# A vision-transformer tower on one core: squares and their spread, tile order, projection parts, and scores ahead

## The diff under test

ScalarE takes all 18 squares. TensorE multiplies a fixed 0/1 matrix by the table of sums, and VectorE picks three sums (and a column for epsilon) for each token and adds them; the masks for this are built on VectorE between the patch steps, and the zeroing of two buffers goes from GpSimd to ScalarE. Embedding ends with tiles 1, 2, 0 instead of 0, 1, 2, and the norm goes in that order with GpSimd's powers in two groups. The transposes of the layer norm put the image outside. The projection is in three parts: tokens 0 to 21; tokens 22 to 35 of images 0 to 7; and those of images 8 to 15, whose outputs stand around the first scores. The ring holds four units. The low half of w1 is computed before GpSimd's first product instead of between the products, and its rounding on ScalarE is earlier. The spare transposes are 15, 2, 2, 3, 28 and, new, 6 ahead of the first probabilities, in place of 16, 2, 2, 4 and 22.

```diff
-RING = 3
+RING = 4
...
-PART = ((0, 22), (22, N))
+PART = (((0, 22), (0, B)), ((22, N), (0, B // 2)), ((22, N), (B // 2, B)))
...
-DVE_SQ = 3
-R1_GROUPS = ((0, 2), (2, 5))
+NSUM = C * G + 1
+MASKS = 22
...
-XT_BANK, R1_BANK, EMB_BANK = (0, 1), 2, (3, 4, 5, 6, 7)
-LN1_BANK, QK_BANK = (0, 1, 5, 6, 7), (2, 3, 4, 5, 6, 7)
+XT_BANK, R1_BANK, EMB_BANK = (0, 1), (2, 1), (3, 4, 5, 6, 7)
+LN1_BANK, QK_BANK = (0, 1, 5, 0, 1), (2, 3, 6, 7, 4, 5, 0, 1, 2, 3, 6, 7)
...
-WARM_BANK, WARM_UP, WARM_START, WARM_GAP, WARM_NORM = 2, 16, 2, 4, 22
+WARM_BANK, WARM_UP, WARM_START, WARM_GAP, WARM_NORM, WARM_PROBS = 2, 15, 2, 3, 28, 6
...
-            pool.wait_ge(consts, 6)
...
-            for g, group in enumerate(R1_GROUPS):
-                cols = slice(*group)
-                pool.wait_ge(ms1_ready, 1)
+            pool.wait_ge(consts, 3)
+            def inverse_rms(g):
+                cols = slice(*GROUPS1[g])
+                pool.wait_ge(ms1_ready, g + 1)
                 nc.gpsimd.tensor_tensor(r1[:, cols], ms1[:, cols], neg_half[:, cols], ALU.pow).then_inc(r1_ready, 1)
+            inverse_rms(0)
...
-                pool.wait_ge(y_ready, t + 1)
+                pool.wait_ge(y_ready, {1: 1, 2: 2, 3: 4}[t])
...
             scaled(2)
+            inverse_rms(1)
+            inverse_std(0, GROUPS1[0], 1)
             scaled(3)
-            inverse_std(0, GROUPS1[0], 1)
             inverse_std(0, GROUPS1[1], 2)
...
             pool.wait_ge(w1_high, 2)
+            for i in range(W1_STEPS):
+                low_w1(i)
...
-                if 1 <= u <= W1_STEPS:
-                    low_w1(u - 1)
             for i, group in enumerate(GROUPS2):
                 inverse_std(1, group, len(GROUPS1) + i + 1)
...
             embed(KT - 3, 3)
             pe.wait_ge(xt_ready, 2 * (KT - 1))
+            embed(KT - 2, 1)
+            embed(KT - 2, 2)
+            pe.wait_ge(xt_ready, 2 * KT)
+            for t in (1, 2):
+                embed(KT - 1, t).then_inc(emb_ps, 1)
             embed(KT - 2, 0)
-            embed(KT - 2, 1)
-            pe.wait_ge(diag_ready, 2)
-            pe.wait_ge(consts, 3)
-            pe.wait_ge(masks, 12)
-            for t in range(NT):
-                last = nc.tensor.matmul(bank[R1_BANK][:, t:t + 1],
-                                        ss_diag[:, TN[t]:TN[t] + P // B, :].rearrange("p n b -> p (n b)"),
-                                        ones[:], start=True, stop=True)
-            last.then_inc(r1_ps, 1)
-            pe.wait_ge(xt_ready, 2 * KT)
             embed(KT - 1, 0).then_inc(emb_ps, 1)
-            embed(KT - 1, 1).then_inc(emb_ps, 1)
-            for t in range(2, NT):
+            def token_sums(g):
+                for t in range(*GROUPS1[g]):
+                    last = nc.tensor.matmul(bank[R1_BANK[g]][:, t * NSUM:(t + 1) * NSUM],
+                                            of_bh[:, TN[t]:TN[t] + P // B, :].rearrange("p n b -> p (n b)"),
+                                            ss3[:], start=True, stop=True)
+                last.then_inc(r1_ps, 1)
+            pe.wait_ge(ss_ready, C * G + 1)
+            pe.wait_ge(masks, MASKS)
+            token_sums(0)
+            for t in range(3, NT):
                 if t == NT - 1:
                     embed(KT - 3, t)
                 embed(KT - 2, t)
                 embed(KT - 1, t).then_inc(emb_ps, 1)
+                if t == 3:
+                    token_sums(1)
             pe.wait_ge(ms1_ready, 1)
             keep_warm(WARM_NORM)
             def transpose_ln1(t):
                 pe.wait_ge(xn_ready, t + 1)
                 for k in range(2):
                     last = nc.tensor.transpose(bank[LN1_BANK[t]][0:EH, k * ROWS[t]:(k + 1) * ROWS[t]],
-                                               xn[0:ROWS[t], t, k * EH:(k + 1) * EH], ident[0:ROWS[t], 0:ROWS[t]])
+                                               xn[0:ROWS[t], t, k * EH:(k + 1) * EH], to_bn[ROWS[t]][:])
                 last.then_inc(ln1_ps, 1)
-            def project(part):
-                n0, n1 = PART[part]
-                for s in range(4):
-                    o = 4 * part + s
-                    if o >= len(QK_BANK):
-                        pe.wait_ge(q_ready, o - len(QK_BANK) + 1)
+            def project(part, outs):
+                (n0, n1), (b0, b1) = PART[part]
+                for s in outs:
                     for k in range(2):
                         last = nc.tensor.matmul(
-                            bank[QK_BANK[o % len(QK_BANK)]][0:QR, 0:B * (n1 - n0)],
+                            bank[QK_BANK[4 * part + s]][0:QR, 0:(b1 - b0) * (n1 - n0)],
                             wqk[:, k, 2 * s:2 * s + 2, :].rearrange("r g f -> r (g f)")[:, 0:QR],
-                            xnT[:, k, :, n0:n1], start=(k == 0), stop=(k == 1))
+                            xnT[:, k, b0:b1, n0:n1], start=(k == 0), stop=(k == 1))
                     last.then_inc(qk_ps, 1)
             for t in range(3):
                 transpose_ln1(t)
             pe.wait_ge(xnT_ready, 3)
             pe.wait_ge(wqk_in, 32)
-            pe.wait_ge(consts, 6)
-            project(0)
+            pe.wait_ge(consts, 3)
+            project(0, (0, 1))
             for t in range(3, NT):
                 transpose_ln1(t)
+            project(0, (2, 3))
             pe.wait_ge(xnT_ready, NT)
-            project(1)
+            project(1, range(4))
             def scores(u):
-                pe.wait_ge(q_ready, 4)
-                pe.wait_ge(k_ready, 6)
-                pe.wait_ge(kd_ready, 2)
+                ch = u * UNIT // (B // 2)
+                pe.wait_ge(q_ready, 2 * (ch + 2))
+                pe.wait_ge(k_ready, 3 * (ch + 2))
+                pe.wait_ge(kd_ready, ch + 2)
...
+                if u == 0:
+                    pe.wait_ge(k_ready, 9)
+                    pe.wait_ge(kd_ready, 3)
+                    keep_warm(WARM_PROBS, PT_BANK[0])
                 pe.wait_ge(p_ready, u + 1)
                 if u >= 2:
                     pe.wait_ge(pT_ready, u - 1)
@@ -502,6 +515,8 @@
                 pe.wait_ge(pT_ready, u + 1)
                 pe.wait_ge(kp_ready, 2 * (u + 1))
+                if u == 0:
+                    pe.wait_ge(q_ready, 6)
...
+            pe.wait_ge(q_ready, 2)
+            project(2, (0, 1))
             scores(0)
             scores(1)
             keys(0)
-            scores(2)
+            project(2, (2, 3))
+            for u in range(2, RING):
+                scores(u)
             probs(0)
             for u in range(NU):
...
-            nc.scalar.activation(k_bd[:, 1].rearrange("r b g j -> r (b g j)"),
-                                 ident[0:QR, 0:1].broadcast_to([QR, B * 2 * HPAD]), ACT.Copy, scale=0.0) \
-                .then_inc(kz_ready, 1)
+            zero = ident[:, 1:2]
+            for p in range(2):
+                nc.scalar.activation(k_bd[:, p].rearrange("r b g j -> r (b g j)"),
+                                     zero[0:QR, :].broadcast_to([QR, B * 2 * HPAD]), ACT.Copy, scale=0.0) \
+                    .then_inc(kz_ready, 1)
             patches = x_sb.rearrange("p c (r w f) -> p c w r f", r=PATCH, w=G)
-            n = 1
             for c in range(C):
                 act.wait_ge(x_in[2 * c], 16)
                 act.wait_ge(x_in[2 * c + 1], 16)
-                for w in range(G - (DVE_SQ if c == C - 1 else 0)):
-                    act.wait_ge(ss_ready, n)
+                for w in range(G):
+                    act.wait_ge(ss_ready, c * G + w + 1)
                     nc.scalar.activation(squares[:], patches[:, c, w], ACT.Square,
-                                         accum_out=ss3[:, c, w:w + 1]).then_inc(ss_ready, 1)
-                    n += 1
-            act.wait_ge(masks, 12)
-            for t in range(NT):
-                act.wait_ge(y_ready, t + 1)
-                if t >= 1:
-                    act.wait_ge(ms2_ready, t)
+                                         accum_out=ss3[:, c * G + w:c * G + w + 1]).then_inc(ss_ready, 1)
+                if c == 0:
+                    nc.scalar.activation(p_sb[:].rearrange("r u k j -> r (u k j)"),
+                                         zero[0:SP, :].broadcast_to([SP, RING * 8 * HPAD]), ACT.Copy, scale=0.0) \
+                        .then_inc(kz_ready, 1)
+            def round_w1(k):
+                nc.scalar.activation(w1_hi[0:EH + 1 - k, k, :], w1[0:EH + 1 - k, k, :], ACT.Copy).then_inc(w1_high, 1)
+            act.wait_ge(masks, MASKS)
+            for i, t in enumerate((1, 2, 0, 3, 4)):
+                act.wait_ge(y_ready, i + 1)
+                if i >= 1:
+                    act.wait_ge(ms2_ready, i)
                 nc.scalar.activation(y_sq[0:ROWS[t], :], y[0:ROWS[t], t, :], ACT.Square,
                                      accum_out=ms2[0:ROWS[t], t:t + 1]).then_inc(ms2_ready, 1)
+                if i == 2:
+                    act.wait_ge(w1_in, 32)
+                    round_w1(0)
             act.wait_ge(xr_ready, KT)
```

(159 more changed lines are left out.)

9 lines of the change are left out of this document (3 added, 6 removed).

## The program it belongs to

```python
def tok(x, g1, Wp, bp, g2):                      # x: (16, 3, 96, 96)
    p = patches of 16 x 16 x 3                   # (16, 36, 768)
    y = p * rsqrt(mean(p * p) + 1e-4) * g1
    y = y @ Wp + bp                              # (16, 36, 192)
    return y * rsqrt(mean(y * y) + 1e-4) * g2

def attn(x, w_qkv, w_out):                       # 12 heads of 16
    q, k, v = split(x @ w_qkv)                   # v is not used
    w = softmax(einsum('binh,bjnh->bijn', q, k) * 192 ** -0.5, axis=2)
    return einsum('bijn,bjnh->binh', w, k) @ w_out

def ffn(x):                                      # tokens 6..35; tokens 0..5 by gated pairs of experts
    return gelu(x @ W1 + b1) @ W2 + b2

h = tok(x)
h = h + attn(layernorm(h))
h = h + ffn(layernorm(h))
```

## Baseline

| | |
|---|---|
| median of 3 runs | 108.91 us (106.34, 108.91, 108.91) |
| the profiled execution's own time | 106.41 us |
| its span | 104.6 us |
| PE busy | 89.3 us (85%) |
| DVE busy | 57.8 us (55%) |
| ACT busy | 44.8 us (43%) |
| POOL busy | 27.9 us (27%) |
| chain that ended last | PE 67%, DVE 17%, POOL 5%, issue 5%, ACT 3% |

### Profiler output for the unedited kernel

How to read it: one execution, slowest core, us unless ns; L and a number is a source line. 1 busy time by engine, 2 the same in 40 slices (tenths; PEclk the granted TensorE clock), 3 DMA queues, 4 the chain that set the end, 5 groups by cost and what they waited for, 6 DMA issues and landing times.

```text
span 104.6 us, 1786 instructions
## 1 busy us (share of the span) xinstructions
PE 89.3 (85%) x618; PEld 76.4 (73%) x618; DVE 57.8 (55%) x169; ACT 44.8 (43%) x123; POOL 27.9 (27%) x53
## 2 busy tenths in 40 slices
PE   4939999899469787779999998598999999999960
PEld 4829997899336486669999997494346887779950
DVE  4987278939668443963446892369896330122120
ACT  5774592005350295443546999602276424100000
POOL 7800000055539600084325552022740000000000
PEclk9995899999999999975558999999999999999998
DMA  2999930536999999999100000000000000000120
GB/s 22 280 295 236 238 58 0 156 102 104 274 236 244 235 220 253 336 327 318 44 0 0 0 3 6 0 0 0 0 0 9 0 0 0 0 6 28 48 65 28
DMA packets 11541, 10.91 MB, mean 104 GB/s; under 512 B 3590, under 2 KB 9542, under 8 KB 11532
## 3 DMA queue, kind: packets, MB, share of 16 engines
q1 hardware_dynamic: 11260, 10.79, 41.4%
q10 hardware_dynamic: 272, 0.00, 0.1%
HBM read 10.35 MB, written 0.44 MB: 103 GB/s over the span
## 4 chain that ended last, share of the span: by engine, by line
PE 67%; DVE 17%; POOL 5%; issue 5%; ACT 3%; DVEq 0%; POOLq 0%; ACTq 0%
PE bank L448 8%; PE bank L592 8%; PE bank L657 7%; PE bank L509 7%; PE bank L474 6%; PE bank L382 5%; PE bank L496 4%; PE bank L536 3%; DVE to_hb L787 3%; PE bank L375 3%; PE bank L486 3%; PE bank L570 3%; ACT x_buf L696 2%; PE bank L638 2%; PE bank L644 2%
## 5 line engine op out<-in xcount | busy, mean ns | idle before, releaser
L382 PE MATMUL bank<-wp_g,xT_buf 128*128 128x192 f32 (+1 forms) x60 | 11.8, 347 | 0.0
L382 PEld LDWEIGHTS bank<-wp_g,xT_buf 128*128 128x128 f32 (+1 forms) x60 | 10.4, 196 | 0.0
L342 POOL TENSOR_TENSOR p_sb<-s_sub,e_inv 108x288 f32<-108x288 f32 x8 | 5.3, 668 | 17.8 <-DVE e_inv L986 17.8
L448 PE MATMUL bank<-x_buf,oT 96*112 96x352 f32 (+1 forms) x32 | 8.3, 411 | 1.8 <-ACT x_buf L696 1.8
L474 PE MATMUL bank<-k_bd,xr_buf 112*108 112x72 f32 x64 | 8.9, 297 | 0.6 <-DVE k_bd L1005 0.6
L474 PEld LDWEIGHTS bank<-k_bd,xr_buf 112*108 112x108 f32 x64 | 8.6, 217 | 1.1 <-issue 1.1
L509 PE MATMUL bank<-pT,kp 100*96 100x108 f32 x64 | 8.8, 289 | 0.2 <-issue 0.2
L363 PE MATMUL bank<-ident 128*128 128x128 f32 x46 | 7.6, 326 | 1.5 <-POOL ones L286 1.5
L448 PEld LDWEIGHTS bank<-x_buf,oT 96*112 96x112 f32 x32 | 5.5, 176 | 4.1 <-ACT x_buf L696 2.3
L509 PEld LDWEIGHTS bank<-pT,kp 100*96 100x96 f32 x64 | 8.0, 193 | 0.4 <-issue 0.4
L680 ACT ACTIVATE squares<-x_buf 96x256 f32<-96x256 f32 x15 | 6.2, 417 | 4.3 <-DMA x_buf<-in_x_dram 3.8
(11 more groups left out here) (126 smaller groups left out, 180.8 us busy)
## 6 DMA issues: line engine op xcount, KB each, us to landing
a<-in_L_ffn_A_W_dram SPq DMA_DIRECT2D x10, 576.0 KB, 10.6
x_buf<-in_x_dram SPq DMA_DIRECT2D x6, 288.0 KB, 6.6
wp_g<-in_L_tok_Wp_dram SPq DMA_DIRECT2D x2, 288.0 KB, 5.7
x_buf<-in_L_ffn_moe_W_dram SPq DMA_DIRECT2D x1, 576.0 KB
w<-in_L_ffn_moe_W_dram SPq DMA_DIRECT2D x1, 576.0 KB, 8.0
oT<-in_L_attn_w_qkv_dram SPq DMA_DIRECT2D x2, 144.0 KB, 7.0
out_dram<-xn SPq DMA_DIRECT2D x3, 96.0 KB
wo<-in_L_attn_w_out_dram SPq DMA_DIRECT2D x6, 24.0 KB
```

The costliest lines, as they stand in the source:

```text
L382: return nc.tensor.matmul(bank[EMB_BANK[t]][0:ROWS[t], 0:E], xT[:, kt, TN[t] * B:TN[t + 1] * B], wp_g[:, (kt % 2) * C + kt // 2, :], start ...
L448: last = nc.tensor.matmul(bank[QK_BANK[o % len(QK_BANK)]][0:QR, 0:B * (n1 - n0)], wqk[:, k, 2 * s:2 * s + 2, :].rearrange("r g f -> r (g f ...
```

## Forecast, written ahead of the run

One chain through norms, projection and first softmax, then TensorE, was taken to set the pace. From 106.41 us, 2.5 us, 3 us and some drift gave 101, set at 101.3 us for the higher median; range 98.3 to 105.5 us.

## Timing with the edit

The edit saved 5.6% of the run time.

The changed kernel takes 100.31 us (median of 4 runs, 99.86 to 100.85). The kernel before, with one more run beside it, takes 107.62 us (106.27 to 108.91). The ratio is 0.9438, with a 95% interval of 0.9357 to 0.9519: faster by 5.6%, where the medians of all runs lie 6.8% apart. The profiled executions stand at 106.41 us and 100.36 us, their spans at 104.6 and 98.2 us.

A forecast was written before the change was run, and what follows sets the result against it.

The forecast's parts named there:

- the matmuls and transposes put into the gap keep the clock: Attention, TensorE's idle time from 44 to 45 us: new matmuls, a fourth unit of scores and six spare transposes fill it.
- The worth of the clock: Attention: some 9.5 us at half speed shrink by up to 4.5 us; 70% of that, 3 us, taken as likeliest.
- The norm: GpSimd's product for tile 3 no longer stands ahead of the power that the chain waits for: 0.6 us earlier.
- The scores 3.1 to 3.5 us earlier: Start of the first scores, from the earlier norm, the closed gap in the projection and the part moved behind them.
- The warning that the clock may fall elsewhere: The strongest way to the other side: the clock drops for 10 us in the feed-forward part, costing 5 us.
- Half of the second part: Projection: of the second part's 3.29 us, half moves behind the first scores, 1.6 us.
- The gap of 1.26 us between the parts: Projection: transposes and ScalarE's copies between the first and second part now run under the first part.
- The first product 2.5 us earlier: Attention's first product: the earlier scores less VectorE's added copies leave about 2.5 us, against a start at 44.33 us before.
- The 0.8 us for two more copies of q: Ahead of the attention's first sums: VectorE has two more copies of q, an estimated 0.8 us lost.
- The term for the schedule: Work up to the attention's first product: about 2.5 us gained from the earlier norm and scores, less the copies of q.
- The sum: Whole kernel: 2.5 us at the first product, 3 us from the clock and some drift, against the profiled 106.41 us.
- The 109 us named as the worst case: Clock drops in feed-forward (5 us), ScalarE waits for w1 in the norm (2 us), saved 2.5 us gone; slower 0.03.

## Looking back

### Why the prediction was right, and where its steps missed

The forecast was 101.3 us with 98.3 to 105.5; measured were 100.31 us, against 107.62 before.

**Main cause.** TensorE's clock no longer falls in the attention. Before, the clock was 0.50 (1.2 GHz) from about 45.6 to 55.8 us, behind a stretch in which TensorE waited 1.2 us for the first product. From the first product to the last copy of the values the kernel before took 22.45 us and the changed kernel 17.64 us, which is 4.8 us of the 6.4 us between the spans. The kernel before with nothing but 14 spare transposes in that gap took 17.61 us for the same stretch, and its span fell from 104.6 to 99.8 us, again by 4.8 us. On one chip all four of its runs had a mean clock of 0.983 or more, and none of seven runs without the spare transposes had more than 0.967. The Trainium skill, on the page "TensorE: Matmul & The Clock Gate" under "Terms", puts the cost of the low clock at its duration times one less the granted share: an estimate of 10.2 x 0.5 = 5.1 us by that rule, against the 4.8 us that the traces show.

That a filled gap keeps the clock is shown for the spare transposes. Which part of the changed kernel's own work does it is not. In eight kernels, one execution of each traced, the three with nothing in the gap had the fall (22.45, 24.16 and 24.16 us for the stretch) and the five with some work there did not (17.6 to 17.9 us), but the last column has no limit that parts them. The new order also closes two breaks of TensorE in the projection, of 1.26 and 0.58 us. They do not decide it either: with 14 spare transposes the kernel before has both breaks and no fall, and the kernel with the third part ahead of the scores has neither and fell.

| kernel | first product, us | last copy of values, us | between them, us | work in the gap | longest wait of TensorE in the gap, us |
|---|---|---|---|---|---|
| before | 44.33 | 66.78 | 22.45 | none | 1.22 |
| before, 14 spare transposes | 44.38 | 61.99 | 17.61 | spares | none |
| changed | 42.75 | 60.39 | 17.64 | third part, fourth scores, 6 spares | 0.30 |
| changed, no spares | 44.41 | 62.05 | 17.64 | third part, fourth scores | 0.81 |
| changed, ring of three, w1 in the loop | 41.68 | 59.60 | 17.92 | third part, 6 spares | 1.07 |
| the same, no spares | 41.41 | 59.34 | 17.93 | third part | 1.60 |
| the same, third part ahead of the scores | 44.15 | 68.31 | 24.16 | none | 1.34 |
| only the part ahead of the projection changed | 43.00 | 67.16 | 24.16 | none | 1.25 |

**The step that the matmuls and transposes put into the gap keep the clock** was right in kind and loose in its reason. It counted on all of them. Without the six spare transposes the clock stayed at 1.00 in the traced attention, with TensorE busy for 0.96 us of 44 to 46 us; with the third part of the projection alone it stayed there in spite of an idle stretch of 1.60 us, while a kernel with nothing in the gap fell behind 1.34 us. So the length of the last idle stretch does not decide it, and a run can go either way: with the third part alone two of six runs came out at a mean clock of 0.91 and 106 to 107 us, and with nothing in the gap one of six kept 0.994 and took 98.16 us. That spares make the fall rarer is likely (13 of 13 runs of the three kernels with spares in the gap had a mean clock of 0.965 or more, against 22 of 39 runs of the five without), but for the six of the changed kernel it is not shown.

**The worth of the clock** was mis-sized: 70% of 4.5 us was taken, 3 us, because other engines would limit at full clock. They did not: the stretch gave 4.8 us. This concerns the profiled execution. Of the 19 runs of the kernel before beside the experiments, on two chips, 13 had a mean clock of 0.966 or more; in a span of 101.6 us that leaves an estimated 6.9 us at half speed in the whole kernel (0.034 x 101.6 / 0.5), so they did not have the fall of 10.2 us in full. Against four such runs (mean 104.0 us) the 14 spare transposes gained 1.4 us, and the changed kernel with three units and w1 in the loop 3.5 us. There the clock is the smaller part of the gain.

**The norm** was mis-sized too: 0.6 us earlier were forecast, with nothing for the squares. The first normalised tile was begun 1.5 us earlier (26.85 against 28.31), and 0.9 to 1.0 us earlier in four of the five other kernels with the same front (27.31 to 27.45). The lasting part is GpSimd's power: it starts 0.24 us after the start of the sum that feeds it (25.80 against 25.56 us), where it was 1.12 us before (27.31 against 26.19), 0.9 us and not 0.6. The forecast priced only the product's own 0.59 us; GpSimd had also waited until 26.76 us for VectorE to write the tile that this product reads. The rest is an earlier sum (25.56 against 26.19 us), behind token sums that end at 20.58 instead of 21.86 us; in those four kernels the sum came at 26.02 to 26.15 us, so that part comes and goes between runs.

**The scores 3.1 to 3.5 us earlier**: 2.2 us in the changed kernel's trace (38.61 against 40.79), as the clock takes a part back: the first two outputs of the projection took 4.31 us, mostly at a clock of 0.50, and 2.62 us in the kernel with three units and w1 in the loop, whose clock held, 1.7 us less. In that run the scores began at 37.51 us, 3.3 us earlier than before. The warning that the clock may fall elsewhere came true, only for 3.4 us (29.9 to 33.3) instead of 10.

That 3.3 us fits the forecast is in part luck, since two of its terms were too large. Half of the second part, 1.6 us, was said to move behind the first scores; but of the third part's four outputs two still stand ahead of them, and the projection's matmuls ahead of the scores fell from 8.28 to 7.36 us, by 0.9 us. The gap of 1.26 us between the parts shrank to the 0.39 us of two transposes, by 0.9 us. The norm gave 0.9 us instead of 0.6. The last 0.6 us the forecast did not name: before, TensorE waited 0.58 us for the last copy of k ahead of the first scores, and two outputs of the third part now stand in that wait.

**The first product 2.5 us earlier**: 1.6 us in the trace (42.75 against 44.33), and 2.7 us in the run without the fall in the projection (41.68 against 44.38 of the kernel before with spare transposes). The 0.8 us for two more copies of q ahead of the first sums was right within 0.2 us: 3.3 us at the scores become 2.7 us at the product, 0.6 us less.

**The fourth unit ahead and w1 outside the loop** carry almost nothing: with three units and w1 in the loop the kernel took 100.52 us, against 100.31 us not measured side by side, and the stretch from the first product to the last copy 17.92 us for 17.64.

The order of work by itself is thus worth about 2.4 us: 99.8 us of span for the kernel before with the clock kept in the attention, 97.4 us for the changed kernel with three units, w1 in the loop and no fall between 28 and 55 us. On one chip the runs of these two kernels are 2.1 us apart (102.6 against 100.4 us in the mean). The term for the schedule was 2.5 us. It came close although its parts did not all hold.

**The sum.** In the trace 1.6 us came at the first product and 4.8 us behind it, 6.4 us, where 2.5 and 3 us were added up. One term was too large and the other too small, so the nearness of 101.3 to 100.31 us owes something to luck. The 109 us named as the worst case do not follow from their terms: 101.3 + 5 + 2 + 2.5 is 110.8 us.

### What to carry to other kernels

Before an engine's long stretch is tuned, read the granted clock of the stretch and what TensorE did just ahead of it: in the execution profiled here a gap of 1.2 us was followed by ten microseconds at half clock, which cost 4.8 us, twice as much as all the reordering gained. Spare transposes are the cheap test of what the clock is worth. Real work moved into such a gap saves its time ahead of it (two outputs of the projection, 0.9 us); that it keeps the clock as surely as they do is not shown. Compare kernels by several runs with the mean clock of each, as one run can show or hide 8 to 10 us of this kind.

### What the runs showed of the hardware

One and the same kernel, on one chip and in one batch, took 98.16 us at a mean clock of 0.994 and 108.57 us at 0.904. The fall is not set by the program alone. The Trainium skill, on "TensorE: Matmul & The Clock Gate" under "What's actually happening", says that the gate has two levels and that the window in which it watches activity is free-running, not tied to the start of a kernel; every stretch read here away from a change of level shows 0.50 or 1.00, and the spread of the runs fits the second, though no trace shows the window itself.

A fall does not need a long idle stretch, and a partly idle one does not always bring it: 1.2 us of waiting was followed by a fall in the kernel before, and 1.60 us was not with the third part as the only filler. Nor does full work end a fall at once: the low clock lasted 3.4 us in the changed kernel's projection, 10.2 us in the attention of the kernel before and 13.6 us (44.8 to 58.5) in that of the kernel with only its front changed, and TensorE was busy for nearly all of each.

The fastest run of all, 98.16 us, has no work of the third part between the scores. Beside it the kernel with that work took 99.1 to 99.4 us at the same clock. Taking work out of the gap may thus gain 1 us when the clock holds, at the price of about 10 us when it does not; it is one run, and it was not traced.
